# A graph-network kernel whose edge passes split f32 messages by views, copy table slices on ScalarE and compare four interleaved tiles at once

### Which function is being tuned?

```python
# _L0_gnn_ref, five times
h = _leaky(x @ W1[l] + b1[l]) @ W2[l] + b2[l]
e = _leaky(edge_attr @ We1[l] + be1[l]) @ We2[l] + be2[l]
msg = h[src] * e * dot_scale[l]
agg = jax.ops.segment_sum(msg, dst, num_segments=n)
...
# _L3_gnn_ref, once
msgs = jax.nn.relu(node_inputs[src] + edge_inputs)
agg = jax.ops.segment_sum(msgs, dst, num_segments=node_inputs.shape[0])
```

### Which lines change?

The message and its two remainders stay f32 in one ring, and the bf16 part of each is no longer cast: a view takes every second 16-bit half of it, the upper one. ScalarE no longer casts and instead copies the table slices. The target one-hots are no longer stored or loaded; each pass makes all eight of a group in one comparison. One-hots of four tiles lie interleaved, so that the comparison reads ids and a spread iota in runs of four, and TensorE reads one tile's matrix with a step of four. In the count stage GpSimd no longer makes target one-hots; VectorE makes them, and the source ones four tiles at a time.

```diff
-        msg = carve(2, 512)
-        res = carve(2, 512)
-        parts = carve(RING, 3, 512, dt=BF16)
+        parts = carve(RING * 3, 512)
         hot = carve(RING, GT * P, dt=BF16)
...
+        def part(g, c):
+
+            return parts[:, g.r * 3 + c, :]
+
+        def upper_half(v):
+
+            return v.bitcast(BF16).rearrange("p (a b) -> p a b", b=2)[:, :, 1]
...
-            def load_hot(s, base):
-
-                if not s.known or s.i >= RING:
-                    sp.wait_ge(scattered, base + s.lag(RING).i + 2)
-                    hold(sp)
-                sp.dma_start(hot[:, s.r:s.r + 2, 0:KEEP * P], ohdD[bass.ds(s.i, 2)].rearrange("g p f -> p g f")).then_inc(hot_loaded[s.r // 2], 16)
...
-            def half_hots(t, r):
-                i = t * U + r
-                pool.wait_ge(ids_masked, i + 1)
-                if past(i, 2):
-                    pool.wait_ge(half_done, i * 2 - 2)
-                    pool.wait_ge(dst_stored[r % 2], t * 32 + 16 * (r // 2))
-                hold(pool)
-                for m in range(QUAD, GT):
-                    last = pool.tensor_scalar(ohD[:, r % 2, m, :], iota1b[:, 0:P], idm[:, r % 2, GT + m:GT + m + 1], None, ALU.is_equal)
-                last.then_inc(ohd_made, 1)
...
-            def upper(s, base, positive):
+                act.wait_ge(tab_mid, nth + 1)
+                act.wait_ge(tab_lo, nth + 1)
+
+            def slice_tables(s, base, names):
+                if not s.known or s.i >= RING:
+                    act.wait_ge(gathered, base + s.lag(RING).i + 1)
+                    hold(act)
+                for q in range(2):
+                    last = act.copy(slices[:, s.r, q, :], flat(tabq)[:, bass.ds(names[s.r * 2 + q], 6 * D)])
+                last.then_inc(sliced, 1)
+
+            def rectify(s, base):
                 if s.lag(2).live():
                     g = s.lag(2)
                     act.wait_ge(m_ready, base + g.i + 1)
-                    if not g.known or g.i >= RING:
-                        act.wait_ge(scattered, base + g.lag(RING).i + 1)
-                    if positive:
-                        act.activation(parts[:, g.r, 0, :], msg[:, g.r % 2, :], ACT.Relu).then_inc(hi_ready, 1)
-                    else:
-                        act.copy(parts[:, g.r, 0, :], msg[:, g.r % 2, :]).then_inc(hi_ready, 1)
-
-            def middle(s, base):
-                if s.live(3):
-                    g = s.lag(3)
-                    act.wait_ge(res_ready, base + g.i + 1)
-                    act.copy(parts[:, g.r, 1, :], res[:, g.r % 2, :]).then_inc(mid_ready, 1)
+                    act.activation(part(g, 0), part(g, 1), ACT.Relu).then_inc(hi_ready, 1)
 
             def edge_pass(base, positive, col):
                 v = list(starts(SCALAR, 0, *ACT_SHARE))
+                names = list(tables_of(SCALAR, 0))
                 for r in range(U):
                     load_edges(act, v, Step(0, r), *ACT_SHARE, col, edge_loaded)
 
                 def body(s):
                     if s.r == 0 and (not s.known or RING <= s.i < NG):
                         hold(act)
+                        names[:] = tables_of(SCALAR, s.t)
                         v[:] = starts(SCALAR, s.t, *ACT_SHARE)
-                    upper(s, base, positive)
+                    if s.live():
+                        slice_tables(s, base, names)
+                    if positive:
+                        rectify(s, base)
                     if not s.known or RING <= s.i < NG:
-                        hold(act)
+                        if not s.known or s.i >= RING:
+                            act.wait_ge(m_ready, base + s.lag(RING).i + 1)
+                            hold(act)
                         load_edges(act, v, s, *ACT_SHARE, col, edge_loaded)
-                    middle(s, base)
                 steps(act, body)
...
+                    src = ohS[:, r % 2, h * QUAD * 2 * P:(h + 1) * QUAD * 2 * P].rearrange("p (i j) -> p j i", j=QUAD)
+                    dst = ohD[:, r % 2, h * QUAD * P:(h + 1) * QUAD * P].rearrange("p (i j) -> p j i", j=QUAD)
                     if past(i, 1):
                         pe.wait_ge(ohs_kept, i * 4 + (2 * h - 2))
                         pe.wait_ge(c_added[4 * h + 3], i)
                     for j in range(4):
-                        m = 4 * h + j
                         for k in range(2):
-                            pe.matmul(bank(2 * h + k)[:, j * P:(j + 1) * P], ohS[:, r % 2, m, k * P:(k + 1) * P], identb[:, :], start=True, stop=True)
-                        last = pe.matmul(bank(4 + 2 * h + j // 2)[:, j % 2 * 2 * P:(j % 2 + 1) * 2 * P], ohD[:, r % 2, m, :], ohS[:, r % 2, m, :], start=True, stop=True)
+                            pe.matmul(bank(2 * h + k)[:, j * P:(j + 1) * P], src[:, j, k * P:(k + 1) * P], identb[:, :], start=True, stop=True)
+                        last = pe.matmul(bank(4 + 2 * h + j // 2)[:, j % 2 * 2 * P:(j % 2 + 1) * 2 * P], dst[:, j, :], src[:, j, :], start=True, stop=True)
...
             def scatter(g, j, w):
+                own = hot[:, g.r, j // QUAD * QUAD * P:(j // QUAD + 1) * QUAD * P].rearrange("p (d j) -> p j d", j=QUAD)
                 for c in range(3):
-                    last = pe.matmul(pacc[:, bass.ds(w[j], D)], hot[:, g.r, j * P:(j + 1) * P], parts[:, g.r, c, j * D:(j + 1) * D],
+                    last = pe.matmul(pacc[:, bass.ds(w[j], D)], own[:, j % QUAD, :], upper_half(part(g, c)[:, j * D:(j + 1) * D]),
...
+            dve.tensor_copy(iota4[:, :, :], over(iota1b[:, :], QUAD)).then_inc(iota_spread, 1)
+            dve.wait_ge(iota_spread, 1)
+
+            def spread(ids, n):
+
+                return ids.rearrange("p (q j) -> p q j", j=QUAD).unsqueeze(2).to_broadcast([P, GT // QUAD, n, QUAD])
+
+            iotas = iota4[:, 0:P, :].unsqueeze(1).to_broadcast([P, GT // QUAD, P, QUAD])
+
+            def dst_hots(t, r):
                 i = t * U + r
-                if m == 0:
-                    dve.wait_ge(ids_masked, i + 1)
-                    if past(i, 2):
-                        dve.wait_ge(half_done, i * 2 - 2)
-                    if past(i, 2):
-                        dve.wait_ge(dst_stored[r % 2], t * 32 + 16 * (r // 2))
-                if m < QUAD:
-                    dve.tensor_scalar(ohD[:, r % 2, m, :], iota1b[:, 0:P], idm[:, r % 2, GT + m:GT + m + 1], None, ALU.is_equal)
-                last = dve.tensor_scalar(ohS[:, r % 2, m, :], iota1b[:, :], idm[:, r % 2, m:m + 1], None, ALU.is_equal)
-                if m % 4 == 3:
-                    last.then_inc(hots_ready, 1)
+                dve.wait_ge(ids_masked, i + 1)
+                if past(i, 2):
+                    dve.wait_ge(half_done, i * 2 - 2)
+                hold(dve)
+                dve.tensor_tensor(ohD[:, r % 2, :].rearrange("p (q d j) -> p q d j", q=GT // QUAD, j=QUAD), iotas,
+                                  spread(dstl[:, bass.ds(i * GT, GT)], P), ALU.is_equal).then_inc(ohd_made, 1)
+
+            def src_hots(t, r, q):
+                dve.tensor_tensor(ohS[:, r % 2, q * QUAD * 2 * P:(q + 1) * QUAD * 2 * P].rearrange("p (i j) -> p i j", j=QUAD), iota4[:, :, :],
+                                  each(idm[:, r % 2, q * QUAD:(q + 1) * QUAD], 2 * P), ALU.is_equal).then_inc(hots_ready, 1)
 
             two = []
 
@@ -1733,10 +1711,14 @@
                         dve.wait_ge(c_added[(m - 1) % GT], i + (1 if m else 0))
                     dve.tensor_tensor(own, own, bank(4 + m // 2)[:, m % 2 * 2 * P:(m % 2 + 1) * 2 * P], ALU.add).then_inc(c_added[m], 1)
                     if not past(i, NG - 1) or not isinstance(i, int):
-                        one_hots(*chunk(t, r, 1), m)
-
-            for m in range(GT):
-                one_hots(0, 0, m)
+                        if m == 0:
+                            dst_hots(*chunk(t, r, 1))
+                        if m in (1, QUAD):
+                            src_hots(*chunk(t, r, 1), m // QUAD)
...
-                    dve.tensor_tensor(hot[:, g.r, KEEP * P:].rearrange("p (a b) -> p a b", a=MADE), each(iota1b[:, 0:P], MADE),
-                                      over(dstl[:, bass.ds(g.i * GT + KEEP, MADE)], P), ALU.is_equal).then_inc(hot_made, 1)
-
-            names = []
-
-            def slice_tables(s, base):
-
-                if s.live(0):
-                    if s.r == 0:
-                        hold(dve)
-                        names[:] = tables_of(DVE, s.t)
-                    if not s.known or s.i >= RING:
-                        dve.wait_ge(gathered, base + s.lag(RING).i + 1)
-                        hold(dve)
-                    for q in range(2):
-                        last = dve.tensor_copy(slices[:, s.r, q, :], flat(tabq)[:, bass.ds(names[s.r * 2 + q], 6 * D)])
-                    last.then_inc(sliced, 1)
+                    dve.tensor_tensor(hot[:, g.r, :].rearrange("p (q d j) -> p q d j", q=GT // QUAD, j=QUAD), iotas,
```

(113 more changed lines are left out.)

### Where does the old version spend its time?

One profiled execution on the slowest core, in us unless ns is written; L12 is line 12 of the kernel. 1 busy time (PEld: TensorE's weight loads), 2 busy tenths in 40 slices (PEclk: granted clock), 3 DMA queues, 4 the chain that ended last, 5 costly groups with the idle time before them and its releaser, 6 DMA issues. The chain is left out here.

```text
span 7435.7 us, 277493 instructions
## 1 busy us (share of the span) xinstructions
PE 5673.2 (76%) x87510; PEld 4657.3 (63%) x87511; DVE 5253.1 (71%) x14769; ACT 2933.6 (39%) x5054; POOL 3134.9 (42%) x4856
## 2 busy tenths in 40 slices
PE   4888888874655547777677777676989998999777
PEld 3666666652444437767677677676866776777676
DVE  7545545558999968878788788788865554555698
ACT  2444444432444444334344344343743332333343
POOL 2666666666777725445355355353000000000254
PEclk9888888885555569989899899898769998999999
DMA  2666666651222268868688588586531111111497
GB/s 75 176 174 175 177 175 180 175 155 43 73 73 73 72 214 227 214 167 225 159 219 225 156 228 224 154 225 171 191 147 63 63 63 46 63 63 63 110 236 201
DMA packets 1403295, 1098.83 MB, mean 148 GB/s; under 512 B 1012405, under 2 KB 1171820, under 8 KB 1393466
## 3 DMA queue, kind: packets, MB, share of 16 engines
q1 hardware_dynamic: 887994, 797.65, 35.4%
q0 software_dynamic: 224768, 240.90, 13.6%
q10 hardware_dynamic: 290304, 57.05, 4.3%
HBM read 815.28 MB, written 278.78 MB: 147 GB/s over the span
## 5 line engine op out<-in xcount | busy, mean ns | idle before, releaser
L545 POOL DMA_DIRECT2D big<-rows x2592 | 1416.3, 546 | 3317.2 <-issue 2283.5
L1314 PE MATMUL ps<-big 128*128 128x64 bf16 x41472 | 1918.3, 193 | 649.5 <-DVE big L1829 233.4
L1314 PEld LDWEIGHTS ps<-big 128*128 128x128 fp8e4 x41472 | 1684.5, 98 | 729.8 <-issue 716.9
L1326 PE MATMUL ps<-big 128*128 128x64 bf16 x20736 | 1732.8, 194 | 13.9 <-issue 8.5
L816 POOL DMA_INDIRECT rows<-big x800 | 1024.7, 1281 | 632.2 <-issue 359.3
L1326 PEld LDWEIGHTS ps<-big 128*128 128x128 bf16 x20736 | 1068.1, 98 | 25.2 <-issue 16.9
L1035 ACT CAST big<-big 128x512 bf16<-128x512 f32 x720 | 445.4, 619 | 935.8 <-DVE big L1829 935.8
L1605 DVE SCALAR_TENSOR_TENSOR big<-big 128x1000 f32<-128x1000 f32 (+1 forms) x300 | 359.7, 1199 | 598.1 <-ACT big L922 430.5
L1274 PE MATMUL ps<-identb,big 128*128 128x128 bf16 x2304 | 449.9, 298 | 389.3 <-DVE big L1717 325.1
L1229 PEld LDWEIGHTS ps<-big 128*125 128x125 f32 (+1 forms) x4800 | 682.5, 212 | 99.9 <-issue 56.7
L1041 ACT CAST big<-big 128x512 bf16<-128x512 f32 x864 | 534.0, 618 | 451.4 <-issue 332.9
(11 more groups left out here) (264 smaller groups left out, 9604.1 us busy)
## 6 DMA issues: line engine op xcount, KB each, us to landing
big<-ohsD SPq DMA_DIRECT2D x432, 512.0 KB, 3.8
big<-ohdD SPq DMA_DIRECT2D x432, 320.0 KB, 4.3
big<-rows POOLq DMA_DIRECT2D x2592, 32.0 KB, 3.7
big<-rows SPq DMA_DIRECT2D x2592, 32.0 KB, 3.6
big<-maskD SPq DMA_DIRECT2D x50, 1600.0 KB, 6.7
big<-rows ACTq DMA_DIRECT2D x1728, 32.0 KB, 3.6
big<-keyT SPq DMA_DIRECT2D x100, 488.3 KB
maskD<-big SPq DMA_DIRECT2D x25, 1600.0 KB, 6.2
```

Source lines behind the costliest of these rows:

```text
L545: eng.dma_start(edge[:, s.r, j, :], rows[bass.ds(v[s.r * (hi - lo) + j - lo], P), col]).then_inc(landed[s.r], 16)
L1314: last = pe.matmul(pG[g.r][:, j * D:(j + 1) * D], ohsR[:, g.r, at:at + P].bitcast(F8), slices[:, g.r, q, (3 * k + c) * D:(3 * k + c + 1) * D],
L1326: last = pe.matmul(pacc[:, bass.ds(w[j], D)], hot[:, g.r, j * P:(j + 1) * P], parts[:, g.r, c, j * D:(j + 1) * D], start=False, stop=False ...
```

### How long did it take before?

| | before |
|---|---|
| median of 3 runs | 7439.55 us (7439.49 to 7458.45) |
| span of the profiled execution | 7435.7 us |
| TensorE matmuls busy | 5673.2 us (76%) |
| TensorE weight loads busy | 4657.3 us (63%) |
| VectorE busy | 5253.1 us (71%) |
| ScalarE busy | 2933.6 us (39%) |
| GpSimd busy | 3134.9 us (42%) |
| count stage (1746 to 2608 us) | VectorE busy 780.96 of 862 us, granted clock 0.55 |
| stretch of the first edge pass (2750 to 3150 us) | VectorE busy 351.97 of 400 us, TensorE 303.98, granted clock 1.00, DMA share 0.85 |

### What did the forecast say?

The prediction took VectorE to bound both stages that the change touches, the edge passes and the count stage. From 7440 us it took off 370 us and 70 us, giving 7000 us, range 6880 to 7230.

### Faster or slower?

New time over old: 0.9953, so close to no change.

The changed kernel takes 7409.79 us (median of 17 runs, 7366.8 to 7532.5) where the kernel before, in 17 runs beside it, takes 7442.36 us. The ratio is 0.9953, 95% interval 0.9939 to 0.9968: faster by half a per cent, and not the 7000 us of the forecast. One run of each kernel (8125.02 and 7532.5 us) was in a slower state and doesn't enter the ratio.

The account below looks back on a forecast made before the run.

Parts of the forecast that it names:

- That VectorE's work in a step falls from 2.66 to 2.43 us: Edge passes: slice copies leave VectorE and the 1024-element comparison runs at double rate, 0.68 us, so its step becomes 2.43 us.
- That TensorE is busy 2.30 us of a step, so that little waiting stays and the step can fall to 2.60 us: Edge passes: some waiting stays beside TensorE's 2.30 us; a step of 2.60 us saves 0.43 us over 864 steps, 370 us.
- That strided scatter operands could act against the change: Edge passes: scatter matmuls slowed by strided operands would act like the slow comparison; no size given, slower kernel 0.09 in all.
- That three wide comparisons replace about 2.5 us of narrow ones in the count stage: Count stage: three comparisons of 0.6 us replace them, adds lose work hiding their chain; gain 0.5 us a group, 70 us.
- That the comparison might stay at its old rate and take 1.22 us, the way forecast for a slower kernel: Wide comparison at one element a cycle: steps near 3.05 us, count stage gains about 1 us a group, 7600 us; slower 0.09.

### Why was the prediction wrong?

**The main cause.** The change makes the kernel 33 us faster where 440 us were forecast. In the edge passes (six passes of 144 steps, a step handling one group of eight tiles) it shortens VectorE's work about as forecast, but TensorE's own sequencer takes over at once as the limit. Between the matmuls of its steps it loads the PSUM addresses of the target blocks into registers, takes the loop's branch and works out addresses, and TensorE is idle for 0.48 us of a step of 2.85 us. With the target blocks given as constants, so that TensorE neither loads registers nor works out addresses, the changed kernel took 7141.82 us instead of 7409.79, and the kernel before 7384.67 us instead of 7445.67 (one run each). In their profiles the six edge passes together get 230 us shorter by it after the change and 38 us before it. The count stage is the second part: it got 78 us longer where 70 us less were forecast. With its three wide comparisons cut in seven pieces the changed kernel took 7278.83 us.

**That VectorE's work in a step falls from 2.66 to 2.43 us: right.** The wide comparison was forecast at 0.68 us and takes 684 ns; VectorE is busy 2.49 us a step. The rule that I leaned on, unit step and 16 bits for double rate (the Trainium skill, "VectorE: DVE Perf Modes", "What auto-detection actually checks"), agrees with this trace: 1024 elements in 684 ns, where 384 with a repeated innermost axis took 550 ns.

**That TensorE is busy 2.30 us of a step, so that little waiting stays and the step can fall to 2.60 us: this step failed.** Busy time isn't all of TensorE's step, as it leaves out what the sequencer does between matmuls. The forecast left VectorE 0.17 us of waiting a step (2.60 less 2.43); it stayed at 0.35 us, after 0.37 us before, and what ends it is now TensorE. After the change TensorE is busy for 2.37 us and idle for 0.48 us of a step, 2.85 us in all, and that is the step that was measured. In an idle stretch of 1.23 us looked at closely, all that TensorE's step waits for was done 0.26 us before the stretch began, and the sequencer's register load and address arithmetic filled it. With the registers left out the step became 2.54 us, VectorE's own pace, while the kernel before stayed at 3.01 us. So 0.47 us a step were there to be had (0.20 us of VectorE's work and 0.27 us of waiting, mostly for edge rows) and 0.18 us were got. Over 864 steps that is 156 us where 370 were forecast. The trace of before didn't show it plainly: over 400 us its weight loads waited 105.2 us for "issue", 103 times, but with the registers left out they still waited 107.1 us, 108 times. What it did show is the register load itself, 593 ns in the median and once in two steps.

**That strided scatter operands could act against the change: it did, to a small part.** The scatter's weights, read as every fourth value, take 116 ns a load instead of 98, and since TensorE is the bound this is on the path. With neighbouring values read instead, the kernel took 7366.03 us, 44 us less. The Trainium skill ("SBUF — State Buffer", "Door 1: The DMA port swizzle") has two accesses to each line of 16 bytes run at full rate, which a step of four bf16 values keeps; the 18 ns differ from that, and here the measurement decides.

**That three wide comparisons replace about 2.5 us of narrow ones in the count stage: this step failed, with the wrong sign.** In the trace of before the narrow ones add up to 3.5 us a group of eight tiles (eight of 299 ns and four of 283 ns) and not 2.5, but they didn't cost that: most of it ran while an add waited for the one before it. Adds start 0.64 us apart (medians) with nothing between them and also with a narrow source one-hot between them. A wide comparison, which takes 0.69 us and not 0.6, doesn't fit into that wait and moves the next add to 0.94 to 1.01 us. Five adds of eight are left without any work to hide their wait. The forecast left 0.2 us a group for that loss (2.5 us of narrow comparisons, less 1.8 us of wide ones, less the 0.5 us to be won); it measured 118.2 us in 92 groups, 1.3 us a group. A group went from 863/144 = 6.0 to 941/144 = 6.5 us, where 5.5 was forecast. Cut in seven pieces, the same work takes 827/144 = 5.7 us.

**That the comparison might stay at its old rate and take 1.22 us, the way forecast for a slower kernel:** it didn't happen, as it took 684 ns.

### What carries over to other kernels?

An engine's floor in a step is its work plus what its sequencer does between: before counting on a gain elsewhere, look up the sequencer's own records, above all register loads in the loop, and count what they put between the matmuls of two steps as part of the engine's time. A wait for "issue" alone doesn't tell: in the kernel before it stayed at 107.1 us of 400 when the registers were gone. A wait that the profile puts down to the instruction that ended last may be the sequencer's; take the registers away and see whether the wait goes. In a chain of dependent instructions, small independent ones between the links are free up to the length of the wait (here one of 0.3 us between two adds that start 0.64 us apart anyway), so they are to be cut to fit it and not gathered into large ones.

### What did the runs show that I had not expected?

TensorE's register loads take 592 ns each in the median and come once in two steps; around them, the loop's branch and the address arithmetic TensorE is idle for 0.48 us a step, a sixth of it, and 0.22 us of that stay when the target blocks are constants. The Trainium skill ("DMA: Bandwidth & Descriptors", "Latency and other measured facts") puts the least time of such a load at about 600 ns, and the trace agrees.

Taking the registers out shortens the matmuls of a step too, from 2.14 to 2.07 us, with the strided weights still in place. Whether that is the address arithmetic between the scatters or the fixed blocks wasn't tried.
